# Four graph layers on eight cores: half of the adjacency split early into two rounded parts, its products in layers 1 and 2 taken as three, and the rows of bias and scale loaded by transfer instead of spread by products

## Chip, cores and metric

One Trainium2 chip. The kernel runs one graph on each of 8 cores, with no traffic between cores. The time is the device time of the slowest core in microseconds, lower is better; it is given as the median of several runs.

## What is computed

Each core has node features x (1024 nodes, 128 features) and an adjacency matrix of 1024 x 1024 in float32, sparse, with values between 0.05 and 1. Cut to what matters:

```
h = relu(layernorm(x));  agg = epsilon*h + adj @ h              # layer 0
x = x + silu(rmsnorm(agg @ W1 + b1) * rms_weight) @ W2 + b2     # hidden 512
h = relu(layernorm(x));  y = layernorm(h)*gamma + beta          # layer 1
x = x + h + relu((adj @ y) @ W_rel + b_rel + y @ W_root)
h = relu(layernorm(x));  x = x + adj @ (h @ weight) + bias      # layer 2
h = relu(layernorm(x));  A = (adj != 0)                         # layer 3
for l in range(5):                                              # five steps of a GRU
    agg = A.T @ (h @ weight[l]);  h = gru_cell(agg, h, w_ih, w_hh, b_ih, b_hh)
x = x + h*mask
```

## The kernel before

It is written out by hand, engine by engine, with semaphores. Five tables of words (SP_ORDER, PE_ORDER, ACT_ORDER, DVE_ORDER, POOL_ORDER) give the order in which each engine does its steps; each word names a function and its numbers are its arguments. So the order of the work is a matter of these tables, and a step waits, on its engine, for the semaphores named in its function.

The 1024 nodes are 8 tiles of 128. The adjacency is loaded transposed, in 16 blocks of 128 x 512 (`cols c m`: half c of the receiving nodes, tile m of the sending ones), and a second time as 8 blocks of rows (`rows t`, 128 x 1024), from which VectorE makes the 0/1 matrix for layer 3 (`edge t`). All loads go through the queue of SyncE, in the order of SP_ORDER.

Layers 0 to 2 each form the neighbour sum in one bank of PSUM per half: `gather layer c q` adds, for the two tiles of part q, one product of 128 x 512 each, stationary the features and moving the adjacency block, both float32 (L457). When the four parts of a half are in, ScalarE rounds the sum (`gather`, L703, "hi") and VectorE subtracts that from the sum ("lo", L941). The products with the weights then take three passes of rounded operands (type float32r): hi by hi, hi by the weights' lo, and lo by hi (L407, L408, L411 and, for layer 0, L477, L478, L480). In layer 0, `mlp1 t` makes the hidden tile t from the bias product (`b1 t`, L469) on; ScalarE squares it, GpSimd makes the reciprocal root (`msq`, `rms`), VectorE scales it (`rms t`, L954), ScalarE applies silu, TensorE turns it (`hidT t`, L415), ScalarE and VectorE round the turned tile, and `mlp2 v` takes two tiles at a time. Its result gets a bias on ScalarE (`mlp2 v`, L737), is turned again (`mlpT v`) and added to x. Bias product t from 3 on waits until hidden tile t-3 has been scaled.

Layer 1's input is normalised twice: `centre` and `affine` (VectorE, L921 and L929) write `inner`, with `power` on GpSimd between. Layer 2's input is `scale 3` (VectorE) and `relu3` (ScalarE, L699). `conv layer c` multiplies the sums with the weights; `fold l` (L563) multiplies the GRU's input weights with those of step l and may go anywhere between the loads and layer 3. Layer 3 gathers products of a two-part float16 state with the 0/1 matrix (L583) and has twelve three-pass products in each step; the state's low part comes from GpSimd (`split`, L1148 and L1151), after which it also multiplies z by the old state (`zh`, L1134).

Before the first gather TensorE multiplies the identity with itself (`warm`, `more`, L421). Bias b1, the RMS weights, and the affine rows come as single lines into partition 0 of zeroed tiles and are spread over 128 partitions by three products with a matrix of ones (`spread`, L428, L431, L435); ScalarE copies the results out (L813, L817, L821).

Of the kernel before, what the change touches and what calls it, by code (L numbers as in the profile page):

```python
# [1203 lines left out]
```

## Time and profile before

| | |
|---|---|
| median of 3 runs | 175.69 us (175.62 to 175.99) |
| the profiled execution | 176.71 us |
| its span on the slowest core | 174.9 us (all cores 173.1 to 174.9) |
| TensorE busy | 164.3 us, 94% |
| VectorE, ScalarE, GpSimd busy | 104.0, 76.8, 61.0 us |
| granted TensorE clock, mean per core | 0.987 to 0.993 |
| read from memory | 10.37 MB |

All rows are of the slowest core of one profiled execution. A row of a view by time gives the start in us, the length in us, the engine, the line of the kernel, the operation, output<-inputs, shape, and how many instructions are merged; in brackets the idle time before it and what ended it. A product of float32 operands appears as two records. Matmul lengths in such rows include their tail, which overlaps the next product, so spacing has to be read from starts or from the chain of waits. The clock column gives the granted share of the full TensorE clock.

### The profile page before, as it was taken

What the parts mean: (1) busy time and instruction counts of PE and PEld (TensorE: products, weight loads), DVE (VectorE), ACT (ScalarE), POOL (GpSimd) and SP (SyncE); (2) the same over time, 40 slices, a digit from 0 to 9 for tenths busy, and PEclk for the clock granted to TensorE, in tenths of its full rate; (3) what the DMA queues carried; (4) which work ended last, traced back from release to release, by engine and by line L of the source; (5) the groups of instructions that cost most, each with busy time, mean ns of one, the idle gap of its engine ahead of it and who ended that gap; (6) DMA issues with size and microseconds to landing.
All of it is one profiled execution on the core that took longest, in us unless ns stands there. A gap on an engine that the chain in (4) does not pass through costs nothing.

```text
span 174.9 us, 2294 instructions; the slowest of 8 cores (173.1 to 174.9 us)
## 1 busy us (share of the span) xinstructions
PE 164.3 (94%) x732; PEld 105.7 (60%) x732; DVE 104.0 (59%) x279; ACT 76.8 (44%) x145; POOL 61.0 (35%) x87
## 2 busy tenths in 40 slices
PE   6999699998899999999999999999999999999941
PEld 6945274887744555446665765685578548665830
DVE  3702215689899678958771683376247635733694
ACT  2234337798536222310513851465156316531850
POOL 1404016234339012742344274036406612560220
PEclk9999999999999999999999999999999999999997
DMA  5779999700000340000000000000000000000003
GB/s 150 200 217 279 315 350 329 268 31 2 4 0 0 120 120 0 4 0 0 4 0 0 0 0 4 0 0 0 0 0 0 4 0 0 4 4 0 0 3 117
DMA packets 5056, 11.04 MB, mean 63 GB/s; under 512 B 818, under 2 KB 1203, under 8 KB 5044
## 3 DMA queue, kind: packets, MB, share of 16 engines
q1 hardware_dynamic: 4896, 10.89, 19.8%
q8 instruction: 6, 0.10, 0.2%
q10 hardware_dynamic: 148, 0.01, 0.1%
q14 instruction: 6, 0.05, 0.1%
HBM read 10.37 MB, written 0.52 MB: 62 GB/s over the span
## 4 chain that ended last, share of the span: by engine, by line
PE 72%; DVE 7%; SPq 6%; DMA 5%; ACT 3%; POOL 2%; issue 2%; DVEq 0%; ACTq 0%
PE bank L583 20%; PE bank L457 19%; PE bank L411 6%; PE bank L415 5%; DMA adj_raw<-in_adjT 5%; PE bank L407 5%; PE bank L408 5%; SPq L374 4%; DVE gru_work L1030 2%; POOL h_lo L1151 1%; DVE gru_work L1023 1%; PE bank L563 1%; DVE gru_work L1015 1%; SPq L395 1%; ACT gru_work L801 1%
## 5 line engine op out<-in xcount | busy, mean ns | idle before, releaser
L457 PE MATMUL bank<-adj_raw,cb 128*128 128x512 f32 x64 | 28.7, 596 | 1.5 <-DMA adj_raw<-in_adjT 1.3
L1100 POOL TENSOR_TENSOR rstd<-vareps,neghalf 128x2 f32<-128x2 f32 x20 | 14.5, 732 | 36.1 <-DVE vareps L896 18.8
L1134 POOL TENSOR_TENSOR gru_work<-gru_work,h 128x512 f32<-128x512 f32 x10 | 12.9, 1286 | 33.7 <-ACT gru_work L789 33.7
L457 PEld LDWEIGHTS bank<-adj_raw,cb 128*128 128x128 f32 x64 | 11.8, 190 | 15.3 <-issue 11.7
L583 PE MATMUL bank<-edges,gn_hi 128*128 128x512 fp8e4 x80 | 20.6, 380 | 0.2
L583 PE MATMUL bank<-edges,gn_lo 128*128 128x512 fp8e4 x80 | 20.5, 379 | 0.0
L1005 DVE SCALAR_TENSOR_TENSOR s_lo<-bank,s_hi 128x512 fp32r<-128x512 f32 x10 | 6.9, 692 | 18.6 <-ACT s_hi L769 18.6
L457 PE MATMUL bank<-adj_raw,h 128*128 128x512 f32 x32 | 14.7, 592 | 0.0
L769 ACT ACTIVATE s_hi<-bank 128x512 fp32r<-128x512 f32 x10 | 6.0, 598 | 17.6 <-PE bank L583 17.6
L407 PE MATMUL bank<-h_hi,w_hi 128*128 128x512 f32 x32 | 13.7, 427 | 0.0
L583 PEld LDWEIGHTS bank<-edges,gn_lo 128*128 128x128 f16 x80 | 7.8, 98 | 9.4
L411 PE MATMUL bank<-h_lo,w_hi 128*128 128x512 f32 x32 | 12.8, 399 | 0.4 <-POOL h_lo L1151 0.4
L1151 POOL TENSOR_TENSOR h_lo<-h,h_hi 128x512 fp32r<-128x512 f32 x10 | 12.8, 1280 | 0.8
L407 PE MATMUL bank<-s_hi,w_hi 128*128 128x512 f32 x30 | 12.8, 428 | 0.0
L583 PEld LDWEIGHTS bank<-edges,gn_hi 128*128 128x128 f16 x80 | 7.3, 98 | 9.2 <-issue 1.6
L1148 POOL TENSOR_SCALAR h_hi<-h 128x512 fp32r<-128x512 f32 x10 | 6.2, 621 | 18.3 <-DVE h L1038 12.3
L408 PE MATMUL bank<-h_hi,w_lo 128*128 128x512 f32 x32 | 12.5, 391 | 0.0
L703 ACT ACTIVATE ag_hi<-bank 128x512 fp32r<-128x512 f32 x6 | 3.6, 597 | 19.4 <-PE bank L457 19.4
L411 PE MATMUL bank<-s_lo,w_hi 128*128 128x512 f32 x30 | 11.8, 392 | 0.0
L408 PE MATMUL bank<-s_hi,w_lo 128*128 128x512 f32 x30 | 11.7, 390 | 0.0
L1030 DVE TENSOR_TENSOR gru_work<-gru_work 128x512 f32<-128x512 f32 (+1 forms) x11 | 8.0, 731 | 6.1 <-ACT gru_work L801 6.0
L941 DVE TENSOR_TENSOR ag_lo<-bank,ag_hi 128x512 fp32r<-128x512 f32 x6 | 4.2, 692 | 10.2 <-ACT ag_hi L703 10.0
(131 smaller groups left out, 329.4 us busy)
## 6 DMA issues: line engine op xcount, KB each, us to landing
adj_raw<-in_adjT SPq DMA_DIRECT2D x16, 256.0 KB, 9.4
rows<-in_adj SPq DMA_DIRECT2D x8, 512.0 KB, 10.6
gru_work<-in_weights SPq DMA_DIRECT2D x1, 704.0 KB, 14.3
xb<-in_x SPq DMA_DIRECT2D x2, 256.0 KB, 4.5
gru_work<-in_weights SPq DMA_DIRECT2D x2, 256.0 KB, 9.5
out<-xb SPq DMA_DIRECT2D x1, 256.0 KB, 2.0
out<-xb SPq DMA_DIRECT2D x2, 128.0 KB, 1.9
gru_work<-in_weights SPq DMA_DIRECT2D x1, 192.0 KB, 10.7
```

The lines of the kernel that those rows point to most:

```text
L374: sp.dma_start(adj_raw[:, c, m, :], adjT[m * P:(m + 1) * P, half(c)]).then_inc(adj_in[c * KT + m], 16)
L407: pe.matmul(ps, wh, mh, start=start, stop=False)
L408: pe.matmul(ps, wl, mh, start=False, stop=False)
L411: return pe.matmul(ps, wh, ml, start=False, stop=stop)
L415: last = pe.transpose(ps[:, j * P:(j + 1) * P], source, ident[:, :])
L457: last = pe.matmul(GATHER[c][:, :], (cb, inner, cb)[layer][:, m, :], adj_raw[:, c, m, :], start=(m == 0), stop=(m == KT - 1))
L583: last = pe.matmul(P_S[c][:, :], piece[:, m, :], edges[:, m, half(c)], start=(a == 0 and m == 0 and piece is gn_hi), stop=(a == 1 and m == ...
L1005: dve.scalar_tensor_tensor(s_lo[:, half(c)], P_S[c][:, :], 1.0 / STATE_SCALE, s_hi[:, half(c)].bitcast(F32), ALU.mult, ALU.subtract).then_ ...
L1030: dve.tensor_tensor(rows_of, rows_of, r_t[:, c, within(q)], ALU.mult).then_inc(new_part_done, 1)
L1100: pool.tensor_tensor(rstd[j][:, ts], vareps[j][:, ts], neghalf[:, ts], ALU.pow).then_inc(rstd_done[j], 1)
L1134: pool.tensor_tensor(z_t[:, c, :], z_t[:, c, :], h[:, half(c)], ALU.mult).then_inc(old_part_done, 1)
L1151: pool.tensor_tensor(h_lo[:, half(c)], h[:, half(c)], h_hi[:, half(c)].bitcast(F32), ALU.subtract).then_inc(h_lo_done, 1)
```

## The change

For half 0 of the receiving nodes (c = 0), ScalarE rounds each adjacency block (`adj m`, into adjT_hi) and VectorE makes the rest (adjT_lo). Of layer 1's and layer 2's inputs ScalarE makes a rounded copy (`input layer p`, fn_hi) and GpSimd the rest (fn_lo). `gather 1 0 q` and `gather 2 0 q` then take three products of rounded operands for a tile in place of one float32 product; layer 0 and half 1 stay as they were. The spreading products go, with their lines, ones and copies: b1 is loaded as two single rows (0 and 64) and `share` is 1 in place of 2/128, the RMS weights and the affine rows are loaded to all 128 partitions by two transfers (`broadcast`). All five tables are written anew. The core of the diff:

```diff
 SP_ORDER = [
-    "x 0, cols 0 0, x 1, cols 0 1, cols 0 2, cols 0 3, cols 0 4, cols 0 5, weights 0, cols 0 6",
-    "cols 0 7, cols 1 0, weights 1, columns, cols 1 1, cols 1 2, cols 1 3, cols 1 4, rows 0, cols 1 5",
-    "cols 1 6, cols 1 7, weights 2, rows 1, rows 2, rows 3, weights 3, rows 4, rows 5, rows 6, rows 7",
-    "store 0, store 1 0, store 1 1",
+    "x 0, cols 0 0, columns, cols 0 1, x 1, weights 0, cols 0 2, cols 0 3, cols 0 4, cols 0 5",
+    "cols 0 6, cols 0 7, cols 1 0, cols 1 1, weights 1, rows 0, cols 1 2, cols 1 3, broadcast 0",
+    "cols 1 4, cols 1 5, cols 1 6, cols 1 7, rows 1, rows 2, rows 3, rows 4, weights 2, broadcast 1",
+    "rows 5, weights 3, rows 6, rows 7, store 0, store 1 0, store 1 1",
 ]
 PE_ORDER = [
-    "warm 14, more 8, spread 0, spread 1, spread 2, gather 0 0 0, gather 0 0 1, eps 0 0, eps 0 1",
+    "warm 30, b1 0, b1 1, b1 2, gather 0 0 0, gather 0 0 1, eps 0 0, eps 0 1, gather 0 0 2",
...
-    "mlpT 1, mlp2 2, hidT 6, hidT 7, mlpT 2, mlp2 3, gather 1 0 0, mlpT 3, gather 1 1 0, fold 0",
+    "mlpT 2, mlp2 3, mlpT 3, gather 1 1 0, fold 0, fold 1, gather 1 0 0, gather 1 0 1, yT 0",
...
             def gather(layer, c, q):
...
+                if layer and c == 0:
+                    k = layer % 2
+                    pe.wait_ge(fn_hi_done[layer], q + 1)
+                    if layer == 1:
+                        pe.wait_ge(adj_hi_done, 2 * q + 2)
+                    for m in part_tiles(q):
+                        pe.matmul(GATHER[c][:, :], fn_hi[:, k, m, :], adjT_hi[:, m, :],
+                                  start=(m == 0), stop=False)
+                    pe.wait_ge(fn_lo_done[layer], q + 1)
+                    for m in part_tiles(q):
+                        pe.matmul(GATHER[c][:, :], fn_lo[:, k, m, :], adjT_hi[:, m, :],
+                                  start=False, stop=False)
+                    if layer == 1:
+                        pe.wait_ge(adj_lo_done, 2 * q + 2)
+                    for m in part_tiles(q):
+                        last = pe.matmul(GATHER[c][:, :], fn_hi[:, k, m, :], adjT_lo[:, m, :],
+                                         start=False, stop=(m == KT - 1))
...
+            def adj_hi(m):
+                act.wait_ge(adj_in[m], 16)
+                act.activation(adjT_hi[:, m, :], adj_raw[:, 0, m, :], ACT.Copy).then_inc(adj_hi_done, 1)
+
+            def input_hi(layer, p):
...
+                act.activation(fn_hi[:, layer % 2, part(p), :], src[:, part(p), :], ACT.Copy
+                               ).then_inc(fn_hi_done[layer], 1)
...
+            def adj_lo(m):
+                dve.wait_ge(adj_hi_done, m + 1)
+                dve.tensor_tensor(adjT_lo[:, m, :], adj_raw[:, 0, m, :], adjT_hi[:, m, :].bitcast(F32),
+                                  ALU.subtract).then_inc(adj_lo_done, 1)
...
+            def input_lo(layer, p):
+                pool.wait_ge(fn_hi_done[layer], p + 1)
+                pool.tensor_tensor(fn_lo[:, layer % 2, part(p), :], (None, inner, cb)[layer][:, part(p), :],
+                                   fn_hi[:, layer % 2, part(p), :].bitcast(F32), ALU.subtract
+                                   ).then_inc(fn_lo_done[layer], 1)
...
             def rms_norm(t):
                 dve.wait_ge(rrms_done, t + 1)
                 if t == 0:
-                    dve.wait_ge(rows_made, 1)
+                    dve.wait_ge(rms_in, 16)
```

Some of what the tables move, as the instructions stand on the engines (L numbers after the change are those of the new file; the semaphores in brackets are what an instruction waits for).

TensorE in layer 0, from the first product of half 1 on (adj_raw by cb is a gather product, gn_lo by cb the epsilon term, bias_mix by share the bias product, w and ag a hidden tile). Before:

```order
L457 MATMUL bank1<-adj_raw,cb 128x512 [waits adj_in8,normed0]
L457 MATMUL bank1<-adj_raw,cb 128x512 [waits adj_in9]
L444 MATMUL bank1<-gn_lo,cb 128x128 [waits normed0,eps_made]
L444 MATMUL bank1<-gn_lo,cb 128x128
L469 MATMUL bank2<-bias_mix,share 128x512 [waits bias_mix_done,share_done]
L469 MATMUL bank3<-bias_mix,share 128x512
L444 MATMUL bank1<-gn_lo,cb 128x128 [waits normed0,eps_made]
L444 MATMUL bank1<-gn_lo,cb 128x128
L469 MATMUL bank4<-bias_mix,share 128x512
L477 MATMUL bank2<-w_hi,ag_hi 128x512 [waits ag_hi_done00,w1_lo_done]
```

After the change:

```order
L472 MATMUL bank1<-adj_raw,cb 128x512 [waits adj_in8,normed0]
L472 MATMUL bank1<-adj_raw,cb 128x512 [waits adj_in9]
L492 MATMUL bank2<-w_hi,ag_hi 128x512 [waits ag_hi_done00,w1_lo_done]
L493 MATMUL bank2<-w_lo,ag_hi 128x512
L495 MATMUL bank2<-w_hi,ag_lo 128x512 [waits ag_lo_done00]
L441 MATMUL bank1<-gn_lo,cb 128x128 [waits normed0,eps_made]
L441 MATMUL bank1<-gn_lo,cb 128x128
L492 MATMUL bank3<-w_hi,ag_hi 128x512 [waits ag_hi_done00]
```

The three bias products have moved ahead of the first gather product, and the first hidden tile comes before the epsilon terms.

VectorE at the same time (adjT_lo is the adjacency's low part). Before:

```order
L941 TENSOR_TENSOR ag_lo<-bank0,ag_hi 128x512 [waits ag_hi_done00]
L1061 TENSOR_TENSOR w_lo<-gru_work,w_hi 128x512 [waits w_hi_done]
L936 TENSOR_SCALAR edges<-rows 128x1024 [waits rows_in0]
L954 SCALAR_TENSOR_TENSOR hid<-bank2,rrms,rms_b 128x512 [waits rows_made,rrms_done]
L954 SCALAR_TENSOR_TENSOR hid<-bank3,rrms,rms_b 128x512 [waits rrms_done]
```

After the change:

```order
L962 TENSOR_TENSOR ag_lo<-bank0,ag_hi 128x512 [waits ag_hi_done00]
L957 TENSOR_TENSOR adjT_lo<-adj_raw,adjT_hi 128x512 [waits adj_hi_done] x5
L952 TENSOR_SCALAR edges<-rows 128x1024 [waits rows_in0]
L975 SCALAR_TENSOR_TENSOR hid<-bank2,rrms,rms_b 128x512 [waits rms_in,rrms_done]
L957 TENSOR_TENSOR adjT_lo<-adj_raw,adjT_hi 128x512 [waits adj_hi_done] x2
L975 SCALAR_TENSOR_TENSOR hid<-bank3,rrms,rms_b 128x512 [waits rrms_done]
```

Five subtractions stand ahead of the first scaled tile and two behind it.

TensorE at the end of layer 2 (gru_work is a fold, ident by ca the turn of h0, w and ag conv 2 1, edges by gn the first recurrent gather). Before:

```order
L457 MATMUL bank1<-adj_raw,cb 128x512
L563 MATMUL bank2<-gru_work 128x384 [waits conv_relu_done]
L563 MATMUL bank3<-gru_work 128x384 [waits conv_relu_done]
L415 MATMUL bank5<-ident,ca 128x128 [waits y_lo_done,normed4]
L415 MATMUL bank5<-ident,ca 128x128 x3
L543 MATMUL bank7<-w_hi,ag_hi 128x128 [waits ag_lo_done21,fold_lo_done,ag_hi_done21]
...
L583 MATMUL bank0<-edges,gn_hi 128x512 [waits gn_hi_done,ag_lo_done20,edges_done]
```

After the change:

```order
L472 MATMUL bank1<-adj_raw,cb 128x512
L577 MATMUL bank3<-gru_work 128x384 [waits conv_relu_done]
L557 MATMUL bank7<-w_hi,ag_hi 128x128 [waits ag_lo_done21,fold_lo_done,ag_hi_done21]
...
L427 MATMUL bank5<-ident,ca 128x128 [waits y_lo_done,normed4]
L427 MATMUL bank5<-ident,ca 128x128 x3
L597 MATMUL bank1<-edges,gn_hi 128x512 [waits gn_hi_done,ag_lo_done21,edges_done]
```

One fold stands between the last gather product and conv 2 1, and the turn has moved behind conv 2 1.

## Rows read from the trace of the kernel before

**Rows 1.** the page's totals: busy us, share of the span, instructions

```profile
PE 164.3 (94%) x732; PEld 105.7 (60%) x732; DVE 104.0 (59%) x279; ACT 76.8 (44%) x145; POOL 61.0 (35%) x87
```

**Rows 2.** by stretch: its length, PE, PEld, DVE, ACT, POOL busy (instructions), clock, DMA share, GB/s

```profile
21.30:31.20 9.90, 9.90 (x35) 6.03 (x36) 3.64 (x5) 4.82 (x11) 3.56 (x7) 1.00 0.99 339
31.20:47.55 16.35, 15.13 (x107) 13.46 (x106) 13.66 (x39) 13.26 (x31) 6.01 (x13) 1.00 0.19 68
68.40:86.54 18.14, 18.14 (x66) 9.75 (x65) 14.23 (x44) 4.92 (x11) 8.01 (x14) 1.00 0.01 2
```

**Rows 3.** the chain of waits in order of time: start, length, what

```profile
11.83 9.41 DMA adj_raw<-in_adjT
...
41.79 0.48 ACT cb L737
...
54.01 5.15 PE bank L457 x12
...
68.40 10.30 PE bank L457 x24
...
83.50 1.29 PE bank L563 x4
84.80 0.44 PE bank L415 x4
...
90.24 0.23 PE bank L408
```

**Rows 4.** TensorE by time, first 46 us

```profile
1.52 6.97 PE L421 MATMUL bank<-ident 128*128 128x128 f32 x44 [1.52 <-POOL ident L1091]
...
21.28 1.12 PE L457 MATMUL bank<-adj_raw,cb 128*128 128x512 f32 x2 [1.31 <-DMA adj_raw<-in_adjT]
...
45.89 0.35 PE L502 MATMUL bank<-s_hi,w_hi 128*128 128x256 f32 x1 [0.61 <-ACT s_hi L723]
```

**Rows 5.** groups by line and shape: busy us, mean ns | idle before

```profile
L1061 DVE TENSOR_TENSOR w_lo<-gru_work,w_hi 128x512 fp32r<-128x512 f32 x1 | 0.7, 681 | 0.0
...
L703 ACT ACTIVATE ag_hi<-bank 128x512 fp32r<-128x512 f32 x6 | 3.6, 597 | 19.4 <-PE bank L457 19.4
```

**Rows 6.** the load queue by time, and the page's medians to landing (us)

```profile
10.49 0.65 SPq L395 DMA_DIRECT2D gru_work<-in_weights  x1
...
14.14 1.08 SPq L381 DMA_DIRECT2D rows<-in_adj  x1
...
18.62 1.84 SPq L381 DMA_DIRECT2D rows<-in_adj  x3
...
rows<-in_adj SPq DMA_DIRECT2D x8, 512.0 KB, 10.6
gru_work<-in_weights SPq DMA_DIRECT2D x1, 704.0 KB, 14.3
```

**Rows 7.** VectorE and ScalarE by time, in layers 1 and 2

```profile
54.68 1.34 DVE L929 SCALAR_TENSOR_TENSOR h<-h,rstd,affine_b 128x128 f32<-128x128 f32 x2
...
69.74 0.42 ACT L699 ACTIVATE cb<-cb 128x256 f32<-128x256 f32 x1 [1.74 <-DVE cb L912]
...
83.44 0.60 DVE L912 TENSOR_SCALAR ca<-xb,meanvar,rstd 128x128 f32<-128x128 f32 x2 [0.33 <-POOL rstd L1100]
...
84.07 0.63 ACT L755 ACTIVATE gn_hi<-ca 128x512 f16<-128x512 f32 x1
```

**Rows 8.** recurrent step 0, by time

```profile
102.74 0.39 PE L408 MATMUL bank<-h_hi,w_lo 128*128 128x512 f32 x1
...
103.40 1.28 POOL L1134 TENSOR_TENSOR gru_work<-gru_work,h 128x512 f32<-128x512 f32 x1
103.49 0.50 PE L411 MATMUL bank<-h_lo,w_hi 128*128 128x512 f32 x1 [0.36 <-POOL h_lo L1151]
103.82 0.39 PE L407 MATMUL bank<-h_hi,w_hi 128*128 128x512 f32 x1
103.98 1.25 DVE L1030 TENSOR_TENSOR gru_work<-gru_work 128x512 f32<-128x512 f32 x1
```

More of the change, by code:

```diff
@@ L135, in graph_layers @@
         adj_raw = sb("adj_raw", [P, NC, KT, CH], F32)
+        adjT_hi = sb("adjT_hi", [P, KT, CH], F32R)
+        adjT_lo = sb("adjT_lo", [P, KT, CH], F32R)
+        fn_hi = sb("fn_hi", [P, 2, KT, D], F32R)
+        fn_lo = sb("fn_lo", [P, 2, KT, D], F32R)
         edges = sb("edges", [P, KT, N], F8)
@@ L385, in load_columns, with load_rows_of @@
                 sp.dma_start(cols[:, 0:16], t_in["columns"]).then_inc(columns_in, 16)
+            def load_rows_of(k):
+                dst, start, done = ((rms_b, 0, rms_in), (affine_b, H, affine_in))[k]
+                sp.dma_start(dst[:, :], t_in["lines"][start:start + (H, 3 * D)[k]].partition_broadcast(P)
+                             ).then_inc(done, 16)
             def store(c, q=None):
@@ L447, in gather @@
             def gather(layer, c, q):
-                if layer == 2:
-                    pe.wait_ge(relu_done, q + 1)
-                else:
-                    pe.wait_ge(normed[(0, 2)[layer]], q + 1)
                 if layer and q == 0:
                     pe.wait_ge(ag_lo_done[layer - 1][c], 1)
-                for m in part_tiles(q):
-                    if layer == 0:
-                        pe.wait_ge(adj_in[c * KT + m], 16)
-                    last = pe.matmul(GATHER[c][:, :], (cb, inner, cb)[layer][:, m, :], adj_raw[:, c, m, :],
-                                     start=(m == 0), stop=(m == KT - 1))
+                if layer and c == 0:
[15 more added lines that the diff above has]
+                                         start=False, stop=(m == KT - 1))
+                else:
+                    if layer == 2:
+                        pe.wait_ge(relu_done, q + 1)
+                    else:
+                        pe.wait_ge(normed[(0, 2)[layer]], q + 1)
+                    for m in part_tiles(q):
+                        if layer == 0:
+                            pe.wait_ge(adj_in[c * KT + m], 16)
+                        last = pe.matmul(GATHER[c][:, :], (cb, inner, cb)[layer][:, m, :],
+                                         adj_raw[:, c, m, :], start=(m == 0), stop=(m == KT - 1))
                 if q == PARTS - 1:
@@ L659, in _ @@
             run(PE_ORDER, {
-                "warm": keep_warm, "more": keep_warm, "spread": spread, "eps": eps_h, "gather": gather, "b1": mlp1_bias, "mlp1": mlp1,
+                "warm": keep_warm, "eps": eps_h, "gather": gather, "b1": mlp1_bias, "mlp1": mlp1,
                 "hidT": hid_turn, "mlp2": mlp2, "mlpT": mlp_turn, "yT": y_turn, "root": root,
@@ L669, in epsilon, with load_b1 @@
                 act.dma_start(col(EPSC), t_in["epsilon"].partition_broadcast(P)).then_inc(eps_in, 16)
-            def load_lines():
-                act.wait_ge(lines_cleared, 2)
-                act.dma_start(b1_rms_line[0:1, :], t_in["lines"][:, 0:2 * H]).then_inc(b1_rms_in, 16)
-                act.dma_start(affine_line[0:1, :], t_in["lines"][:, 2 * H:2 * H + 3 * D]
-                              ).then_inc(affine_in, 16)
+            def load_b1():
+                act.wait_ge(b1_cleared, 1)
+                for row in (0, P // 2):
+                    act.dma_start(b1_b[row:row + 1, :], t_in["b1"]).then_inc(b1_in, 16)
             def table(k):
@@ L834, in _ @@
             run(ACT_ORDER, {
-                "epsilon": epsilon, "lines": load_lines, "table": table,                 "norm": norm_apply, "relu3": input_relu, "gather": agg_hi, "square": square,
+                "epsilon": epsilon, "b1": load_b1, "table": table,                 "norm": norm_apply, "relu3": input_relu,
+                "input": input_hi, "adj": adj_hi, "gather": agg_hi, "square": square,
                 "silu": silu, "hidT": hidT_hi, "mlp2": mlp_bias, "yT": y_hi_piece, "relu": conv_relu,
@@ L838, in _ @@
                 "1-z": one_minus_z, "n": tanh_n, "hT": nodes_hi, "bias": bias_rounded,
-                "rmsrows": rms_rows, "affine": affine_rows,
                 "weights": weights_hi, "fold": folded_hi})
@@ L852, in make_share @@
                 dve.wait_ge(ident_done, 2)
-                dve.tensor_scalar(share[:, :], ident[:, :], 0.0, 2.0 / P, ALU.mult, ALU.add
+                dve.tensor_scalar(share[:, :], ident[:, :], 0.0, 1.0, ALU.mult, ALU.add
                                   ).then_inc(share_done, 1)
@@ L1152, in split_state @@
                                    ALU.subtract).then_inc(h_lo_done, 1)
-            run(POOL_ORDER, {"ident": identity, "power": norm_power, "msq": mean_square, "rms": rms_power, "weights": weights_lo,
+            run(POOL_ORDER, {"ident": identity, "input": input_lo, "power": norm_power, "msq": mean_square, "rms": rms_power, "weights": weights_lo,
                              "bl2": add_b_l2, "zh": old_part, "split": split_state})
@@ L1175 @@
                blocks(np.transpose(inputs["L3_gnn_weight"], (0, 2, 1)).reshape(-1, P))]
-    lines = [inputs[name] for name in ("L0_gnn_b1", "L0_gnn_rms_weight", "L1_gnn_ln_gamma",
-                                       "L1_gnn_ln_beta", "L2_gnn_bias")]
+    lines = [inputs[name] for name in ("L0_gnn_rms_weight", "L1_gnn_ln_gamma", "L1_gnn_ln_beta",
+                                       "L2_gnn_bias")]
     columns = [inputs["L0_gnn_b2"].reshape(P, 1), inputs["L1_gnn_b_rel"].reshape(P, 1),
@@ L1184 @@
         "weights": c(np.concatenate(weights, axis=1)),
-        "lines": c(np.concatenate(lines).reshape(1, -1)),
+        "b1": c(inputs["L0_gnn_b1"]).reshape(1, -1),
+        "lines": c(np.concatenate(lines)),
     }
```

63 lines of the change are left out of this document (22 added, 41 removed), and 109 rows, old and new, of tables (ACT_ORDER, DVE_ORDER, PE_ORDER, POOL_ORDER).

## The prediction

> **What bounds the kernel now.** I read the page's totals first, then busy time by stage, then the chain of waits, then TensorE's own timeline, and last the engines around the places where the chain leaves TensorE. The totals [rows 1] show TensorE busy in 164.3 of 174.9 us, VectorE far behind with 104.0: what removes TensorE work should pay, unless its cover goes too. By stage [rows 2]: from 21.3 to 31.2 us the transfers run at a share of 0.99; from 31.2 to 47.55 TensorE idles 1.2 us while VectorE is busy 13.7 of 16.35 and ScalarE 13.3, so this is the stage in which side work is dangerous; layer 2 takes 18.1 us, TensorE busy in all of it. The chain [rows 3] is TensorE's product after product, left at few places: the wait for the second adjacency block of half 1, issued at 11.83 and landed 9.41 us later, a bias on ScalarE at 41.79, and the state's low part in recurrent step 0. The layer 2 products run as one piece of 10.30 us without a gap.
>
> The profiled execution took 176.71 us, 1.8 above its span and 1.02 above the median of 175.69; I sum against it and take the difference from the median.
>
> **Price of the split products.** One float32 product of 128x512 stands in the records as two; 24 records take 10.30 us, so 0.858 each. A product of rounded operands follows the one before it in 0.23 us (0.229 over longer pieces) [rows 3], so three cost 0.687. The split takes 0.171 off a product, and there are 16 (eight blocks, half 0, layers 1 and 2): **-2.7 us** of TensorE work, all of it in stages in which TensorE sets the time. The Trainium skill (FP8 and Floating Point Precision, TensorE Precision Notes) says that true FP32 takes four passes, the last of them low by low. The change drops just that one, so by the page a product would cost 3/4 of 0.858 = 0.644 and the term would be -3.4 us; the rows give 0.687 because they hold the real spacing, and I go by them.
>
> **Head, up to the sum of half 0.** The three spreading products lie between the end of the warm-up (1.52 + 6.97) and the first gather [rows 4]; they go, and the copies of their results with them. They gain nothing by themselves, since block transfers pace TensorE afterwards. The warm-up grows from 22 to 30 products: 16 more records at the mean of 0.158 us [rows 4] are 2.5 us at most behind 8.5, so 11.0, and three bias products make it 11.7, at most 1 us later than the spreading products ended. The two gather products that follow take 1.7, and the ones after them wait for their blocks anyway (the part before the wait of 21.28 was paced by arrivals). This costs 0 to 0.3; I take 0. The three bias products (0.23 each) leave the stretch behind the last wait: **-0.7**. The second weights transfer and the columns now stand behind block 1 of half 1 or far ahead of it, so that block is issued one place, 1.3 us, earlier (the weights' issue takes 0.65 [rows 6], and the columns' starts 0.65 before the 11.83 of the chain [rows 3]). Its wait of 1.31 [rows 4] could go whole. Against that, blocks 2 to 7 of half 0 stand one place later, 256 KB, which at 339 GB/s [rows 2] is 0.77 us: then 0.54 remains. Between 0.54 and 1.31 I take the middle: **-0.9**.
>
> **Side work in layer 0.** ScalarE rounds eight blocks (0.60 each by the eviction of the same shape), VectorE subtracts eight (0.68 by the weights' low part) [rows 5]. Seven of either run before 35 us. ScalarE has the room: in this stretch it mostly waits for sums. VectorE is the risk: the low part of the first sum ends near 21.0, then come five subtractions (3.4), one edge block (0.68) and only then the first RMS product, so it ends at 25.8. TensorE now reaches bias product 3, which waits for it, at 21.2 + 2.1 (three products for each of three tiles) + 0.9 (epsilon) + 1.7 (a gather part) = 25.9. At best there is no wait. At worst one subtraction stands behind the low part of weights 1 on GpSimd, 1.28, and the wait is 1.3. Step 0 shows such a pair: an operation of VectorE on two inputs takes 1.25, not the 0.68 of [rows 5], beside GpSimd's product of 1.28 [rows 8]. I take the middle: **+0.7**. The Trainium skill (SBUF — State Buffer, on the shared port pair) says that VectorE with two inputs in SBUF and GpSimd lock each other out for a whole instruction; by this rule, the trace agrees. The scale row also arrives by a transfer of its own, issued about where rows 0 was (14.14): with the 10.6 of such transfers [rows 6] it lands at 24.7, just in time.
>
> **Late in layer 0.** The rounding of hidden tile 6 now goes before the bias of pair 2 on ScalarE. That takes one eviction (0.60) from before that of tile 7, for which TensorE sat 0.61 [rows 4]; about half returns: **-0.3**.
>
> **New waits in layers 1 and 2.** These are what the new order gives back.
> - The last turn of layer 0 stands right behind mlp2 3; before, a gather part lay between. The same pair at 41.79 had the bias of 0.48 and 0.55 between products [rows 3]: **+0.55**.
> - Gather 2 1 1 comes second and needs the relu that ended at 70.16 [rows 7], with the first gather part over at 70.12 (68.40 and four records of 0.43 [rows 3]) and a hand-over of 0.1 to 0.2: **+0.2**.
> - Conv 2 1 waits for both pieces of the sum: 0.60 + 0.68 + 0.2 of hand-overs = 1.5. Two folds (0.65 each) and a turn (0.44) covered it; now one fold is left: **+0.85**.
> - The turn of h0 and the first recurrent gather: two scalings of 0.60 pass after that low part and then a rounding of 0.63 [rows 7], 1.9 with hand-overs, against conv 2 1 (1.3, from the turn's end at 85.24 [rows 3] to 86.54 [rows 2]) and the turn: **+0.45** with the turn's own wait.
> - The inputs' rounding (0.42 by the relu's row [rows 7]) and low parts on GpSimd (0.64 for 256 columns if halved from 1.28 [rows 8], 1.28 as the upper end; 0.7 taken) add 1.1 us behind each affine or relu. The last affines ended at 56.0 [rows 7], and their gather part, the last third of 5.15 us from 54.01 [rows 3], ran at 57.4; fold 1 moves ahead of it, so that it begins later against layer 1's start: 0, up to 0.6 with the upper end. If that cover were gone, late next would be the root product, whose weights' low part follows on GpSimd.
> Two layers: -2.7 + 2.05 = **-0.65** (folds only change places).
>
> **Recurrent steps.** TensorE's work is the same. In step 0 a low product began at 103.49 and the next at 103.82, 1.08 us after 102.74 where two spacings of 0.23 would do [rows 8]: 0.62 lost. Now step 1's gathers go first, 3.5 us, while the state's low part moves behind the old part of half 1 on GpSimd (1.28); that is covered: **-0.6**. The last step keeps its order: 0.
>
> **Sum:** -0.9 - 0.7 + 0.7 - 0.3 - 0.65 - 0.6 = -2.45. 176.71 becomes 174.2; 175.69 becomes **173.2 us**.
>
> **Rivals.**
> *More comes through* (chance 0.20). The wait of bias product 3 is 0 instead of 0.7, and of the four new waits half are hidden because TensorE, further ahead or behind, meets them otherwise: -0.7 - 1.0, **171.5**. For it: each was counted at its full length. Against: each hand-over is one that the trace before shows in that length.
> *VectorE holds layer 0* (0.25). Edge blocks 2 and 3 now stand before RMS tile 4, and the second cannot be converted before its rows land: the three transfers were issued by 20.5 and take 10.6 and more [rows 6], so 31 to 34 with one more transfer ahead. With VectorE busy 13.7 of 16.35 [rows 2], the head's 1.2 us are waited away before layer 1: **174.4**. Against: two edges replace one RMS and one low part that now run earlier, so VectorE's own work after 31 us does not grow.
> *The ports* (0.05). Low parts on either engine lock the other out again and again; the eight of GpSimd would be late by up to 0.7 each, of which one in each layer is on the path: +1.3, **174.5**. For it: the pair of step 0. Against: most low parts have over 1 us to spare.
> *The scale row comes late* (0.08). Its transfer writes one 2 KB line to 128 partitions and shares the rings. If it takes 14.3 us, as the largest weights transfer did [rows 6], it lands at 28.4; the RMS product (0.7) ends near 29.2 and bias product 3 waits 3.4 instead of 0.7: **175.9**, slower. It decides from a landing at 28.2 on. Against: its 256 KB are half of what a rows transfer moves in 10.6.
> *The split does nothing* (0.02): products with the new operands are spaced 0.29 and not 0.23, so that three cost 0.86: 173.2 + 2.7 = **175.9**. Against: each rounded product of the trace, with whatever operands, holds 0.23.
> *Forecast* (0.40).
>
> **Numbers.** About 0.2% (0.35 us) can be told from no change here. Forecast, more, VectorE and ports are faster: 0.90, of which I give 0.02 to no change for worse ends: faster 0.88, same 0.04, slower 0.08. The forecast's own range, by the bounds named (0.4 either way on the block wait, 0.7 on the bias product), is 172.2 to 174.2. For 8 in 10 it reaches to 171.7 and 174.9.
>
> **What would show it.** Right: no idle before the second block of half 1, or below 0.8; groups of 128x512 products with fn_hi and fn_lo spaced by 0.23; layer 2's first gather to the end of conv 2 1 in 16.7 us instead of 18.1; idle of 0.5 to 0.9 at mlp turn 3 and at conv 2 1; step 0 without the wait for h_lo. Wrong: a wait of over 2 us for hid or rms_b near 26 us; spacing of the three products above 0.25; layer 1 beginning later than 46.5.

## The result and the profile after

The changed kernel takes 176.52 us (median of 13 runs, 175.98 to 177.18) against 175.92 us (13 runs) before: ratio 1.003, 95% interval 1.0017 to 1.0042. It is slower by about 0.6 us; 173.2 was forecast. Its profiled execution took 176.32 us, with a span of 174.5 us on its slowest core (all 173.3 to 174.5).

The page's totals of the changed kernel, against [rows 1]:

```profile
PE 163.8 (94%) x758; PEld 108.9 (62%) x758; DVE 110.7 (63%) x285; ACT 84.4 (48%) x159; POOL 70.7 (41%) x95
```

TensorE's busy time hardly falls, and each other engine has 7 to 10 us more. The same stages as in [rows 2], late layer 0 and layer 2, columns as there (the slowest core is core 5 here, core 6 before):

```profile
30.75:46.29 15.54, 13.94 (x94) 11.59 (x92) 14.18 (x41) 11.59 (x28) 5.08 (x10) 1.00 0.58 178
67.53:84.72 17.19, 16.33 (x72) 10.84 (x71) 12.33 (x41) 6.07 (x14) 10.90 (x17) 1.00 0.01 2
```

Both are shorter, so the loss is elsewhere. In layer 2, the chain of waits shows the split's pairs of products at 0.45 to 0.47 us, and TensorE's timeline one new wait, at conv 2 1 (core 3):

```profile
71.12 0.45 PE bank L453 x2
71.58 0.47 PE bank L457 x2
```

```profile
80.13 0.81 PE L577 MATMUL bank<-gru_work 128*128 128x384 f32 x2
81.80 0.30 PE L557 MATMUL bank<-w_hi,ag_hi 128*128 128x128 f32 x1 [0.86 <-DVE ag_lo L962]
```

The block wait of [rows 3] is gone from the chain of the slowest core. It now runs through another transfer, an edge block that stands ahead of the sum's low part on VectorE:

```profile
16.51 14.59 DMA rows<-in_adj
31.12 0.69 DVE edges L952
31.82 0.61 DVE ag_lo L962
32.47 0.50 PE bank L495
```

That cost 0.44 us, on this core alone. To find the loss, I took five points of TensorE's timeline on all eight cores: the first gather product, the end of mlp2 3 (0.48 us behind the start of its last four products, which are spaced 0.12), the first gather product of layer 2, the first recurrent gather, and the turn hT 4 0, the last one before TensorE waits for the final state. Core 3 of before, TensorE by time:

```profile
10.79 3.60 PE L457 MATMUL bank<-adj_raw,cb 128*128 128x512 f32 x8
...
44.96 0.64 PE L506 MATMUL bank<-s_lo,w_hi 128*128 128x256 f32 x4
...
66.29 10.47 PE L457 MATMUL bank<-adj_raw,cb 128*128 128x512 f32 x24
...
84.43 1.04 PE L583 MATMUL bank<-edges,gn_hi 128*128 128x512 fp8e4 x4
...
165.75 0.60 PE L415 MATMUL bank<-ident,h 128*128 128x128 f32 x4
```

And core 3 of the changed kernel:

```profile
10.71 3.60 PE L472 MATMUL bank<-adj_raw,cb 128*128 128x512 f32 x8
...
44.53 0.64 PE L520 MATMUL bank<-s_lo,w_hi 128*128 128x256 f32 x4
45.74 0.44 PE L427 MATMUL bank<-ident,cb 128*128 128x128 f32 x2 [0.57 <-ACT cb L763]
...
66.42 3.60 PE L472 MATMUL bank<-adj_raw,cb 128*128 128x512 f32 x8
...
83.62 1.03 PE L597 MATMUL bank<-edges,gn_hi 128*128 128x512 fp8e4 x4
...
165.94 0.60 PE L427 MATMUL bank<-ident,h 128*128 128x128 f32 x4
```

The stages that these give (us), first for the two kernels:

| stage | before | changed | forecast | measured |
|---|---|---|---|---|
| layer 0, mean of 8 cores | 34.89 (34.60 to 36.62) | 34.45 (34.27 to 35.01) | -1.2 | -0.44 |
| layer 0, cores without a wait for data | 34.6 | 34.3 | -0.3 | -0.34 |
| layer 1 | 20.85 | 21.41 | -0.8, +0.65 for a fold | +0.56 |
| layer 2 | 18.14 | 17.21 | +0.1, -0.65 for the fold | -0.93 |
| recurrent steps | 81.32 | 82.32 | -0.6 | +1.00 |

From layer 1 on, the stages agree within 0.07 us on all cores of an execution, so differences of 0.1 us can be read from one profile, where the total's runs scatter by 1 us. Only layer 0 differs between cores. The -0.44 of layer 0 rests on one core: core 6 of before, the slowest and the one that the prediction read, is the only one of eight with the 1.31 us wait of [rows 4]; without it the mean before is 34.65, and layer 0 gains 0.2.

### The profile page after: what moved, and what is told of

Read it like the earlier page. It is cut to its first block, busy times and chain, and to the rows that moved or that the text cites. A ratio compares the mean times of both kernels' runs of the same rounds, so it can differ in the third digit from the quotient of the medians.

```text
span 174.5 us, 2378 instructions; the slowest of 8 cores (173.3 to 174.5 us)
## 1 busy us (share of the span) xinstructions
PE 163.8 (94%) x758; PEld 108.9 (62%) x758; DVE 110.7 (63%) x285; ACT 84.4 (48%) x159; POOL 70.7 (41%) x95
## 4 chain that ended last, share of the span: by engine, by line
PE 64%; DVE 11%; SPq 8%; DMA 8%; ACT 3%; issue 3%; DVEq 0%; ACTq 0%
PE bank L597 20%; DMA rows<-in_adj 8%; PE bank L423 8%; PE bank L419 7%; PE bank L420 7%; SPq L381 6%; PE bank L472 6%; PE bank L427 5%; PE bank L516 1%; DVE h L945 1%; DVE xb L1014 1%; PE bank L520 1%; DVE ag_lo L962 1%; PE bank L517 1%; PE bank L457 1%
## 5 line engine op out<-in xcount | busy, mean ns | idle before, releaser
L472 PE MATMUL bank<-adj_raw,cb 128*128 128x512 f32 x48 | 21.8, 593 | 0.0
L472 PEld LDWEIGHTS bank<-adj_raw,cb 128*128 128x128 f32 x48 | 8.7, 190 | 8.3 <-issue 7.7
L1178 POOL TENSOR_TENSOR h_lo<-h,h_hi 128x512 fp32r<-128x512 f32 x10 | 13.4, 1338 | 0.8
L420 PE MATMUL bank<-s_hi,w_lo 128*128 128x512 f32 x30 | 11.7, 391 | 0.0
L1175 POOL TENSOR_SCALAR h_hi<-h 128x512 fp32r<-128x512 f32 x10 | 7.2, 718 | 11.1 <-ACT h L786 5.1
L833 ACT ACTIVATE gn_hi<-bank 128x512 f16<-128x512 f32 x8 | 4.8, 598 | 14.0 <-PE bank L427 14.0
L427 PE MATMUL bank<-ident,h 128*128 128x128 f32 x48 | 8.2, 293 | 2.5 <-DVE h L1059 2.4
## 6 DMA issues: line engine op xcount, KB each, us to landing
rms_b<-in_lines SPq DMA_DIRECT2D x1, 256.0 KB, 11.7
```

Source lines behind the costliest of these rows:

```text
L420: pe.matmul(ps, wl, mh, start=False, stop=False)
L427: last = pe.transpose(ps[:, j * P:(j + 1) * P], source, ident[:, :])
L472: last = pe.matmul(GATHER[c][:, :], (cb, inner, cb)[layer][:, m, :], adj_raw[:, c, m, :], start=(m == 0), stop=(m == KT - 1))
L1175: pool.tensor_scalar(h_hi[:, half(c)], h[:, half(c)], 1.0, 0.0, ALU.mult, ALU.add).then_inc(h_hi_done, 1)
L1178: pool.tensor_tensor(h_lo[:, half(c)], h[:, half(c)], h_hi[:, half(c)].bitcast(F32), ALU.subtract).then_inc(h_lo_done, 1)
```

## Experiments

Stages as above; ratios are against runs of the kernel before on the same chip.

| kernel | layer 0, mean (most) | layer 1 | layer 2 | steps | ratio (95%) |
|---|---|---|---|---|---|
| e1 | 34.70 (36.1) | 21.40 | 17.20 | 81.38 | 0.9962 (0.9939 to 0.9984) |
| e2 | 34.91 (35.6) | 20.85 | 18.14 | 82.36 | 1.005 (1.0031 to 1.007) |
| e3 | 34.46 (35.4) | 22.29 | 18.59 | 82.34 | 1.0136 (1.0118 to 1.0154) |
| e4 | 34.50 (36.0) | 22.51 | 17.20 | 82.35 | 1.0075 (1.006 to 1.0091) |
| e5 | 35.18 (36.6) | 21.40 | 17.20 | 84.07 | 1.015 (1.0096 to 1.0204) |
| e6 | 35.10 (36.6) | 20.92 | 17.20 | 82.35 | 1.0008 (0.9982 to 1.0033) |
| e7 | 34.64 (35.2) | 21.29 | 17.20 | 82.34 | 1.0038 (1.0 to 1.0076) |
| e8 | 34.48 (35.1) | 21.40 | 17.18 | 82.46 | 1.0068 (1.0038 to 1.0097) |
| e9 | 35.48 (37.5) | 21.40 | 17.19 | 82.34 | 1.0108 (1.0076 to 1.0141) |
| e10 | 35.75 (37.3) | 20.93 | 17.20 | 81.36 | 0.9996 (0.9976 to 1.0015) |
| e11 | 35.51 (36.4) | 21.40 | 17.20 | 82.06 | 1.0007 (0.9985 to 1.003) |
| e12 | 35.07 (37.3) | 21.40 | 17.20 | 81.57 | 0.9988 (0.9963 to 1.0012) |
| e13 | 34.49 (35.2) | 20.93 | 17.21 | 81.38 | 0.9944 (0.993 to 0.9957) |
| e14 | 34.28 (34.3) | 21.41 | 17.20 | 82.35 | 1.0016 (1.0006 to 1.0025) |
| e15 | 34.29 (34.3) | 20.92 | 17.21 | 81.38 | 0.9929 (0.9917 to 0.9942) |
| e16 | 34.76 (35.3) | 20.85 | 18.13 | 88.14 | 1.0435 (1.0416 to 1.0454) |

**The steps' orders.** e1 puts the steps of before into the changed kernel, e2 the new ones into the kernel before (tables from agg 0 0, GpSimd's from zh 0 0).

> The changed kernel, with the recurrent steps' orders of before on TensorE, ScalarE, VectorE and GpSimd; head and layers 0 to 2 as changed. Theory (the steps' new order costs): in both profiled executions the time from the first recurrent gather to the last turn of step 4's first half is the same on all cores within 0.06 us, 81.3 before and 82.3 after the change. With the old orders it is 81.3 again and the time falls by 1.0 us, to 175.5. Rival (something that the changed head leaves behind slows the steps, whatever their order): it stays 82.3, and the time 176.5.

> The kernel before, with the recurrent steps' new orders on the four engines and nothing else. Theory (the steps' new order costs): first recurrent gather to last turn 82.3 instead of 81.3, time 176.9 instead of 175.9. Rival (the head is the cause): 81.3, no change. A third possibility, that the new order only costs together with the new end of layer 2: between the two.

Both came out by the theory: 81.38 and 82.36. The 1.0 us belongs to the steps' order and to nothing ahead of it.

**Which order.** e5, on TensorE alone:

```diff
-... hn 0 0, zh 0 0, h0T 1 ... r 0 0, z 0 0 ... rh 2 0, zh 2 0, hn 2 0 ... r 2 0, z 2 0
+... hn 0 0, h0T 1 ... r 0 0, zh 0 0, z 0 0 ... rh 2 0, hn 2 0 ... r 2 0, zh 2 0, z 2 0
```

> The changed kernel with two words moved on TensorE: zh 0 0 behind r 0 0 and zh 2 0 behind r 2 0, so that eight groups of three products instead of seven stand between the reset gate's product of half 0 and the turn of half 0's state in steps 0 and 2, as in steps 1 and 3. Theory (the turn of the new state comes too soon): the small waits around the turns of steps 0 to 1 and 2 to 3 (0.95 us together over the step from 1 to 2, which has 0.24) go, and first recurrent gather to last turn falls from 82.3 to between 80.8 and 81.4; time 175.2. Rival (the old part z h, whose products now come later, makes the new state later still, so TensorE waits as long): 82.3 and no change. Second rival (the waits belong to GpSimd's order, zh 0 1 ahead of split 1 0): 82.0.

The theory fell: 84.07. The first turns no longer waited, but zh had covered the turns h0T 1 and hT 1 1 where it stood (0.49 and 0.8 us bare), and hT 2 1 waited 0.89 for a new state that VectorE made late beside GpSimd's split. e8 gave each step the order of step 1, and VectorE kept narg 3 1 behind hT 3 0:

> The changed kernel with every recurrent step in one order, that of step 1, on TensorE, ScalarE and GpSimd: eight groups ahead of the first turn, both gathers of half 0's products behind one group (z), then the second turn, then rh and hn. Theory: each of the four changes of step keeps one wait of 0.24 us and nothing else; first recurrent gather to last turn 80.7 against 82.3, time minus 1.6, 174.9. Rival (what limits a step is ScalarE's and VectorE's chain from the gates to the new state, whatever TensorE's order): 81.3 or more, time 175.5.

Steps 0 to 3 kept the 0.24 us waits, and agg 4 0 1 waited 1.31 us for narg 3 1, with which its order did not fit; 0.49 us were lost at h0T 1. Without that 1.31 it would be 81.1, which wasn't run. Its ratio is above that of the changed kernel by more than the 0.14 us of its steps; the profiled stages don't explain the rest. e11 and e12 divided the new order:

> The changed kernel with step 2 alone in the orders of before (TensorE from agg 2 0 1 to agg 3 1 1, ScalarE and GpSimd in the same step). Steps 2 to 3 hold 1.2 us of small waits in the changed kernel and 0.4 in before. Theory (each order costs in its own place): first recurrent gather to last turn 81.5 instead of 82.3, time minus 0.8. Rival (the steps are one chain, and what one step gives the next takes): 82.0 or more.

```diff
 POOL_ORDER, e12
-zh 0 0, zh 0 1, split 1 0, split 1 1 ... zh 2 0, zh 2 1, split 3 0, split 3 1
+zh 0 0, split 1 0, zh 0 1, split 1 1 ... zh 2 0, split 3 0, zh 2 1, split 3 1
```

> The changed kernel with GpSimd's order of before in the recurrent steps alone: split 1 0 ahead of zh 0 1, and split 3 0 ahead of zh 2 1. Theory (TensorE's order makes the waits, GpSimd's only fits it): the 0.3 us waits for the state's low part in front of r h go, but zh 0 1 and zh 2 1 come 2 us later and the new state of half 1 with them, so the second turns wait: 82.3 or longer, up to 83. Rival (GpSimd's new order is what costs): 81.7 or less, time minus 0.6.

In both the rival held. e11 got 0.27 of the 0.8, and TensorE waited 0.28 for the state at hT 1 1. In e12, two swaps in GpSimd's table give back 0.75 us of the 1.0. GpSimd by time in the changed kernel, step 0 to 1, core 3:

```profile
100.78 1.26 POOL L1161 TENSOR_TENSOR gru_work<-gru_work,h 128x512 f32<-128x512 f32 x1 [4.04 <-ACT gru_work L815]
102.01 1.08 POOL L1175 TENSOR_SCALAR h_hi<-h 128x512 fp32r<-128x512 f32 x1
103.17 1.60 POOL L1178 TENSOR_TENSOR h_lo<-h,h_hi 128x512 fp32r<-128x512 f32 x1
```

VectorE and TensorE beside it:

```profile
97.88 0.69 DVE L1059 TENSOR_TENSOR h<-gru_work 128x512 f32<-128x512 f32 x1
...
101.92 0.69 DVE L1051 TENSOR_TENSOR gru_work<-gru_work 128x512 f32<-128x512 f32 x1 [0.95 <-ACT gru_work L827]
102.65 0.98 DVE L1059 TENSOR_TENSOR h<-gru_work 128x512 f32<-128x512 f32 x1
```

```profile
103.68 0.66 PE L427 MATMUL bank<-ident,h 128*128 128x128 f32 x4
104.10 0.47 PE L419 MATMUL bank<-h_hi,w_hi 128*128 128x512 f32 x1
104.41 0.40 PE L420 MATMUL bank<-h_hi,w_lo 128*128 128x512 f32 x1
104.82 0.51 PE L423 MATMUL bank<-h_lo,w_hi 128*128 128x512 f32 x1
```

The state of half 0 was there at 98.57, but GpSimd sat idle for 4.04 us until 100.78, waiting for the z of half 1, with the split queued behind it. Then it rounded the state while VectorE made the new state of half 1: 1.08 and 1.60 us instead of 0.62 and 1.28, and 0.98 instead of 0.69 on VectorE. In e12, GpSimd:

```profile
99.37 0.62 POOL L1177 TENSOR_SCALAR h_hi<-h 128x512 fp32r<-128x512 f32 x1 [1.92 <-DVE h L1061]
100.08 1.28 POOL L1180 TENSOR_TENSOR h_lo<-h,h_hi 128x512 fp32r<-128x512 f32 x1
101.49 1.27 POOL L1163 TENSOR_TENSOR gru_work<-gru_work,h 128x512 f32<-128x512 f32 x1
```

TensorE there, from the same product on (104.41 above):

```profile
105.00 0.39 PE L422 MATMUL bank<-h_hi,w_lo 128*128 128x512 f32 x1
105.23 0.40 PE L425 MATMUL bank<-h_lo,w_hi 128*128 128x512 f32 x1
105.47 0.39 PE L421 MATMUL bank<-h_hi,w_hi 128*128 128x512 f32 x1
```

The split runs in the idle time, and TensorE does not wait for h_lo. In the changed kernel it does: from 104.41 to the product behind h_lo, at 105.17, pass 0.76 us where two spacings of 0.23 would do, 0.3 lost in step 0 and as much in step 2. Two things come together there, and no run separates them: the late start and the longer operations. By an estimate from these rows the late start alone would have stayed covered: begun at 102.01 and as fast as in e12 (1.99 us from the start of h_hi to the end of h_lo), the low part would be there at 104.0, and TensorE asks for it at 104.64; it was there at 104.77.

e16 put the swap alone into the kernel before:

> The kernel before with GpSimd's new order alone: zh 0 1 ahead of split 1 0, and zh 2 1 ahead of split 3 0. Theory (the low part of the state waits behind the old part of the other half, in either order of TensorE): first recurrent gather to last turn 82.0 to 83.5 instead of 81.3, since the waits for h_lo at steps 0 to 1 and 2 to 3 (0.65 and 0.38 there) grow; time plus 0.7 or more. Rival (GpSimd's order hurts only where TensorE turns the state one group earlier): 81.3, no change.

The steps take 88.14 us (88.1 to 89.7), the theory's sign and far beyond its range. TensorE of core 0:

```profile
100.28 0.60 PE L417 MATMUL bank<-ident,h 128*128 128x128 f32 x4
102.55 0.47 PE L409 MATMUL bank<-h_hi,w_hi 128*128 128x512 f32 x1 [1.68 <-POOL h_hi L1150]
...
104.12 0.50 PE L413 MATMUL bank<-h_lo,w_hi 128*128 128x512 f32 x1 [0.87 <-POOL h_lo L1153]
...
105.31 1.93 PE L585 MATMUL bank<-edges,gn_hi 128*128 128x512 fp8e4 x4
107.03 1.70 PE L585 MATMUL bank<-edges,gn_lo 128*128 128x512 fp8e4 x4
```

TensorE asks for r h ahead of the gathers there, waits 1.68 us for h_hi and then 0.87 for h_lo, in steps 0 and 2 both. By the spacing of the products that is 1.9 and 1.0, so 5.9 for both steps, against 0.8 for h_lo in the kernel before: 5.1 more. The rest is TensorE's clock. Behind the two waits four gather products take 1.72 us (105.31 to 107.03) where they take 0.87 otherwise, for eight products: 1.7 us. The granted clock is at the lower of its two levels, 1.2 instead of 2.4 GHz, for 3.4 us there. The page of the slowest core, whose clock fell twice, shows both places (a 6 among the 9s):

```profile
PEclk9999999999999999999999969999999699999997
```

Cores 1, 3 and 7 have two such stretches and take 89.4 to 89.7, the other five have one. No other kernel's profile has one within the steps. TensorE's new order is thus what makes GpSimd's bearable: with both, in e2, the steps take 82.36.

The new order on TensorE, ScalarE and VectorE has a price too. The kernel before loses 0.65 us at h_lo in step 0 and 0.35 in step 2, by spacing as above, and e12 nothing, yet e12's steps are 0.25 longer. So some 1.25 us are lost elsewhere, in small delays, at turns and gathers of steps 0 and 2 where rows show them; which of the moved words makes which was not tested.

**The split.** e3 leaves the split out: all gathers float32.

> The changed kernel without the split: no adjT_hi, adjT_lo, fn_hi, fn_lo, and all gather products float32, everything else as changed. Theory (the split's products pay, side work gives a little back): the 16 products cost 2.7 us more, and the wait of 0.3 us for the low part ahead of conv 1 0 goes, as does the wait at the hidden tiles that the profiled core showed (0.4): plus 2.0 to 2.7, about 178.9. Rival (VectorE, with its eight subtractions, holds layers 0 and 1, so the split gives back what it saves): within 0.5 us of the changed kernel, 176.5.

Layer 2 is 1.39 us longer, the 8 times 0.171 of the prediction, and layer 1 only 0.88. So the split is worth 2.3 us by the stages; the ratios differ by 0.0106, 1.9 us. e4 tried the bare wait at the last turn of layer 0 (45.74 above):

```diff
-mlp2 3, mlpT 3, gather 1 1 0, fold 0
+mlp2 3, gather 1 1 0, mlpT 3, fold 0
```

> The changed kernel with one word moved on TensorE: gather 1 1 0 ahead of the last turn of layer 0 (mlpT 3), as a gather part stood there before the change. Theory (that turn's wait for ScalarE's bias is bare): the 0.72 us between the end of mlp2 3 and the turn are filled, layer 1 ends 0.6 us earlier, time minus 0.6, 175.9. Rival (layer 1 is bound by VectorE's and GpSimd's work on the inputs behind that turn): the time is waited away ahead of the later gather parts or of conv 1 0, no change.

Layer 1 is 1.1 us longer, which the rival did not go as far as: the turn starts the chain turn, statistics, affine, rounding, low part, and that chain has no slack. A turn that is 1.1 us later moves everything behind it by 1.1. e6 moved the low part of one weights piece:

```diff
 ACT_ORDER
-norm 1 1, adj 7, mlp2 3, weights 2, weights 3
+weights 2, norm 1 1, adj 7, mlp2 3, weights 3
 POOL_ORDER
-power 2 0, power 2 1 ... input 1 3, weights 2, power 1 3
+power 2 0, weights 2, power 2 1 ... input 1 3, power 1 3
```

> The changed kernel with the third weights piece rounded by ScalarE ahead of norm 1 1, and its low part made by GpSimd at about 44 us instead of at 55.3, where VectorE's two additions to x took 1.91 us instead of 0.60 beside it. Theory (VectorE and GpSimd slow each other, and that backlog is what conv 1 0 waits for): the two additions take 1.2 or less, the low part of the sum comes in time, the 0.34 us wait ahead of conv 1 0 goes, time minus 0.3, 176.2. Rival (the collision only moves to the chain behind the last turn of layer 0, which has no slack): layer 1 no shorter, or longer by up to 0.5.

The theory held in the stage, with 0.48 us in layer 1; the time's interval, 0.9982 to 1.0033, does not separate e6 from the changed kernel. In the changed kernel, VectorE and GpSimd on core 3:

```profile
54.59 1.91 DVE L1014 SCALAR_TENSOR_TENSOR xb<-ca,rstd,xb 128x128 f32<-128x128 f32 x2
```

```profile
54.59 0.74 POOL L1130 TENSOR_TENSOR fn_lo<-h,fn_hi 128x256 fp32r<-128x256 f32 x1 [0.94 <-ACT fn_hi L720]
55.28 1.07 POOL L1147 TENSOR_TENSOR w_lo<-gru_work,w_hi 128x384 fp32r<-128x384 f32 x1
```

and VectorE in e6, core 1:

```profile
54.79 1.15 DVE L1016 SCALAR_TENSOR_TENSOR xb<-ca,rstd,xb 128x128 f32<-128x128 f32 x2
```

Alone, two such additions take 0.60 us. The low part of the sum came in time, and conv 1 0 no longer waited 0.34 us for it. The additions still take 1.15: the low part of the input, 0.74 us on GpSimd, stands beside them. e7 put a second fold ahead of conv 2 1:

```diff
-gather 1 1 3, fold 2, root 1, conv 1 1, fold 3, convT 1 ... gather 2 1 3, fold 4, conv 2 1
+gather 1 1 3, root 1, conv 1 1, fold 2, convT 1 ... gather 2 1 3, fold 3, fold 4, conv 2 1
```

> The changed kernel with two folds ahead of conv 2 1, as before the change (fold 3 there; fold 2 between conv 1 1 and its turn; no fold ahead of root 1). Theory of the prediction (folds only change places, and the one missing ahead of conv 2 1 cost 0.85): the wait of 0.86 falls to 0.2, time minus 0.65, 175.9. Rival (each fold covers a wait of its own, and the one that leaves layer 1 bares the low part that conv 1 1 needs): layer 1 gives up 0.65 of work but waits 0.3 to 0.6 more, so that the sum is between 0 and minus 0.3.

The rival held: layer 2 stays at 17.20 with one fold more, layer 1 gains 0.12 only. Folds do change places at next to no gain.

**The head.** On 27 of 88 cores with the changed head (eleven executions) TensorE waits 0.2 to 1.6 us at bias product 3. Core 6 of e5, VectorE and TensorE:

```profile
25.82 0.75 DVE L977 SCALAR_TENSOR_TENSOR hid<-bank,rrms,rms_b 128x512 f32<-128x512 f32 x1 [2.23 <-DMA rms_b<-in_lines]
```

```profile
26.62 0.50 PE L486 MATMUL bank<-bias_mix,share 128*128 128x512 f32 x1 [1.60 <-DVE hid L977]
```

The row is late there. e9 issued it earlier:

```diff
-weights 1, rows 0, cols 1 2, cols 1 3, broadcast 0, cols 1 4 ... rows 3, rows 4, weights 2, broadcast 1
+weights 1, broadcast 0, cols 1 2, cols 1 3, rows 0, cols 1 4 ... rows 3, weights 2, broadcast 1, rows 4
```

> The changed kernel with the transfer of the RMS scale row issued two blocks earlier, ahead of rows 0 and of blocks 2 and 3 of half 1 (rows 0 takes its place), the two small transfers ahead of rows 4, and VectorE's edge blocks 0, 1 and 3 moved behind hidT 0, hidT 2 and rms 7. In the eight profiled executions of kernels with this head, TensorE waited 0.2 to 1.6 us at bias product 3 for the first scaled tile on 16 of 64 cores, and there VectorE waited for the row. Theory (the row sometimes comes late, and the slowest core is mostly one where it did): no core waits for the scaled tile; layer 0 from first gather product to the end of mlp2 3 is within 34.3 to 34.7 on the cores without a wait for a block, and the time falls by 0.4 to 0.8. Rival (the late row and the late blocks are one thing, the memory's rate on that core): TensorE waits as long for blocks 2 and 3 instead; no change.

> The changed kernel with the recurrent steps of before, the third weights piece's low part at 44 us, and the scale row early: the three repairs together. Theory (they lie in different stages, so they add): steps minus 1.0, layer 1 minus 0.5, head minus 0.5; 174.5, that is a ratio of 0.990 to 0.993 against before. Rival (one takes from another, since whatever is earlier meets the next wait): minus 1.2 or less against the changed kernel, 175.3.

In e10 the rival held; e9 went past its rival, with a time 0.8% above the changed kernel's, not equal to it. The waits for the row went, and 10 of 16 cores waited for blocks instead, such as core 2 of e10:

```profile
23.93 1.96 PE L474 MATMUL bank<-adj_raw,cb 128*128 128x512 f32 x4 [0.75 <-DMA adj_raw<-in_adjT]
...
28.05 1.10 PE L474 MATMUL bank<-adj_raw,cb 128*128 128x512 f32 x2 [0.80 <-DMA adj_raw<-in_adjT]
```

VectorE's later edge block also cost a wait of 0.46 for h_lo, on all 16 cores. e14 took 512 KB out of the way (rows 4 also moves behind weights 3, and VectorE's edge blocks move as said below):

```diff
-weights 1, rows 0, cols 1 2, cols 1 3, broadcast 0, cols 1 4 to 1 7, rows 1, rows 2, rows 3, rows 4
+weights 1, cols 1 2, cols 1 3, broadcast 0, cols 1 4 to 1 7, rows 0, rows 1, rows 2, rows 3
```

> The changed kernel with rows 0 loaded behind the last adjacency block instead of ahead of blocks 2 to 7 of half 1 and of the scale row, and each edge block converted two places later on VectorE (none ahead of the first scaled tile, the last two behind the low part of the first sum of layer 2). Theory (the bytes ahead of the scale row and of the blocks decide: 512 KB are 1.5 us at 339 GB/s): TensorE waits neither for a scaled tile nor for a block on any core, layer 0 from the first gather product to the end of mlp2 3 is 34.3 on all eight, where the kernels with the changed head showed 34.8 on average and 35.0 to 37.3 on the slower half; time minus 0.8. Rival (the late transfers are a matter of the memory under eight cores, not of the queue's order): still 35 and more on a third of the cores, time minus 0.2 at most.

Layer 0 is 34.25 to 34.32 on all eight cores, by the theory, and the same in e15. In the time it is not shown: the ratio is 0.0014 lower (0.25 us), the two intervals overlap, and 0.8 us was expected. The slowest core is now the one that begins last (first gather at 11.83). Since loads and edge blocks moved together, the run shows what both do; that the waits were for transfers is what the rows of the other kernels show.

> The changed kernel with the recurrent steps of before and the third weights piece's low part at 44 us; head as changed. Theory (stages add): end of layer 0 to layer 2 20.9 instead of 21.4, steps 81.4 instead of 82.3; time minus 1.5 against the changed kernel, 175.0, ratio to before 0.993 to 0.996. Rival (the slowest core's late loads swallow it): 0.998 or more.

> e13 and e14 together. Theory (three stages, three repairs, each keeps its worth): layer 0 34.3, to layer 2 20.9, steps 81.4; time 174.2, ratio to before 0.990. Rival (VectorE, whose edge blocks now stand later, makes layer 1 or layer 2 longer by what the head gains): 175.0.

Both theories held in the stages, which add up as said, and e13 in the time; e15 falls short of 0.990, for the reason of e14. e15 measures 174.56 us, ratio 0.9929 (0.9917 to 0.9942), the lowest of all; its interval overlaps that of e13, so what e14's part adds to the time is not shown.

## Why the prediction was wrong, step by step

- **Head: "-0.9" for the block wait** failed. It was read from the slowest core of one execution and taken off the median. In three executions with the old head only 4 of 24 cores wait for a block (0.2 to 1.3 us). Layer 0 averages 34.85 on those 24 cores and 34.78 on the 88 with the new head: the head as a whole gave 0.1, not 1.2, because the new head waits for its scale row instead, on 27 of the 88, and for blocks on some. None of these waits is in the changed kernel's own profile: there the row took 11.7 to 13.4 us to land instead of the 10.6 taken, VectorE waited 0.3 to 0.6 for it on four of eight cores, and TensorE on none. The rival "The scale row comes late" had that mechanism, at 1.6 us at most instead of 2.7 more.
- **Bias products, their wait, tile 6 (-0.7, +0.7, -0.3)**: the sum was right, -0.34 on undisturbed cores, its parts less so. The wait for VectorE's side work is 0 there, and the wait for s_hi fell from 0.61 to 0.21 against new ones of 0.23 for silu and 0.13 at a turn. Some 0.4 us of what these parts would give isn't attributed.
- **Split products (-2.7)**: 0.23 spacing and 1.39 us in layer 2 as said; the sum went by the rows, and they were right. The Trainium skill (FP8 and Floating Point Precision, TensorE Precision Notes) gives true FP32 four passes; the 3/4 that the prediction worked out from that would have made layer 2 gain 1.7, and the trace does not bear it out. In layer 1 0.5 of 1.37 us was lost, and e6, which takes one of GpSimd's operations from beside VectorE's, gives 0.48 back.
- **New waits (+2.05)**: conv 2 1 waited 0.86 (0.85 said), the turn 0.72 from end to start (0.55). Gather 2 1 1 and the first recurrent gather did not wait (0.65 said). The rounding of layer 1's inputs was counted 0; the step "0, up to 0.6 with the upper end" took 0.34 at conv 1 0 and all slack of the chain.
- **Recurrent steps (-0.6)** failed in sign: +1.0. The step that failed is "that is covered". The low part of the state stayed uncovered by 0.3 us in steps 0 and 2, because GpSimd began it at 102.01, behind zh 0 1, whose input comes 2 us after the state, and then made it beside VectorE, 0.8 us slower. I asked only how long the operation ahead of it takes, not when that one can begin. e12 puts the price of GpSimd's order at 0.75. The second step that failed is the term counted 0, "TensorE's work is the same": with GpSimd's old order h_lo is covered and 1.0 us is gained there, but 1.25 is lost elsewhere in the steps. -1.0, +1.25 and +0.75 make the +1.0.
- **"The ports" (chance 0.05, +1.3)** came in two places at once, layer 1 (0.48 with what hung on it) and the steps. The Trainium skill (SBUF — State Buffer, Who interferes with whom) says that a VectorE instruction with two SBUF inputs and a GpSimd instruction that reads SBUF exclude each other, and the loser waits. The trace agrees in the main: 102.01 plus 0.62 would end at 102.63, but GpSimd ends at 103.09, 0.48 us after VectorE's 101.92 plus 0.69, where a whole operation behind it would take 0.62.

By the stages measured: -0.1 (layer 0), +0.56, -0.93, +1.00 = +0.5, against +0.6 measured for the median. Against the forecast of -2.45, 1.6 us of the difference lie in the steps, 1.1 in the head and layer 0, 0.3 in layers 1 and 2. That last figure is small by luck: with the fold that changes places, layer 1 came out 0.7 worse than forecast and layer 2 0.4 better.

## What to carry to other kernels

Read a wait on all cores before taking it off a median: a wait of the one slowest core in one profiled execution is not a saving. When an operation is moved behind another on a side engine, ask what that other waits for: its length is the small part; the wait in front of it decides when everything behind it starts, and beside which operations of the other engines it then runs. Look at what TensorE asks for first: the same swap cost 0.75 us where gathers stood in between, and 6.8 us where they did not. A gain in TensorE's work pays where TensorE sets the time, and where a chain of small operations starts at a turn, the turn's own time is what counts.
